# High times high and low part in one 512-column matmul, with four accumulator banks

### Which function is being tuned?

```python
xn = layernorm(x)
q, k, v = xn @ Wq, xn @ Wk, xn @ Wv                      # [1024, 256] per row
weights = softmax(where(causal, q @ k.T / 16, -inf))     # [1024, 1024]
attention = weights @ v
p = sigmoid(xn @ expert_sel.T)                           # [1024, 16], top 4 kept, scaled to sum 1
experts = sum over the 4 chosen e of p_e * (relu(xn @ keys_e) @ values_e)
out = x + attention + experts
```

### Which lines change?

The high and the low part of the down weights, and of V, now lie side by side, and one 512-column matmul with the high part of the other operand makes both products; the two halves go into the two halves of a whole PSUM bank. The third matmul (low times high, 256 columns) adds to the second half. So each of four token tiles in flight has a bank of its own, and VectorE adds the two halves to the residual in two instructions, one after the other. The small jobs lose their two banks and share the two of the scores, outside the start (where they also use two accumulator banks). A scores job of steps 0 to 3 of a row takes one bank, of steps 4 to 7 both. Before each use of a bank TensorE waits for the last user of that bank. The order of work of rows 1 to 15 is written as a table; +, ++ and - mark work of the next row, of the one after it and of the previous one.

```diff
+ROW = """
+S0 E0 A-7 R-3 Q2 U1 I0 Q3 Z0 H1 L1 D0 T+0 PT0 U2 H2 L2 N+1 D1
+S1 E1 A0 V+0 U3 I1 V+1 Z1 H3 L3 D2 T+1 PT1 U4 H4 L4 N+2 D3
+S2 E2 A1 V+2 U5 I2 V+3 Z2 H5 L5 D4 T+2 PT2 U6 H6 L6 N+3 D5
+S3 E3 A2 V+4 U7 I3 V+5 Z3 H7 L7 D6 T+3 PT3 U8 H8 L8 D7 R0
+S4 E4 A3 R1 U9 I4 Z4 V+6 H9 L9 D8 V+7 U10 PT4 H10 L10 C+0 D9
+S5 E5 A4 C+1 U11 I5 Z5 H11 L11 C+2 D10 PT5 U12 H12 L12 C+3 D11
+S6 E6 A5 U13 I6 G+ Z6 Q+0 H13 L13 M++02 D12 PT6 U14 H14 L14 M++24 D13
+S7 E7 A6 U15 I7 Z7 Q+1 H15 L15 M++46 D14 PT7 U+0 H+0 L+0 M++68 D15 R2 N++0
+"""
...
-    return (2, 3, 0, 1)[n % 4] if job in START else n % 2
-
-
-def ring_before():
+    return (2, 3, 0, 1)[n % 4] if job in START else 2 + n % 2
+
+
+def scores_banks(r, i):
+
+    if i >= NT // 2:
+        return 2, 3
+    at = WORK.index(("S", r, i))
+    following = next(work for work in WORK[at:] if work in RING_NUMBER)
+    return 5 - ring_bank(following),
...
+def bank_before():
 
     before, at = {}, {}
-    for n, job in enumerate(RING):
-        before[job] = at.get(ring_bank(job))
-        at[ring_bank(job)] = n
+    for work in WORK:
+        banks = scores_banks(*work[1:]) if work[0] == "S" else (ring_bank(work),) if work in RING_NUMBER else ()
+        if banks:
+            before[work] = [at[b] for b in banks if b in at]
+            at.update((b, work) for b in banks)
     return before
 
 
-RING_BEFORE = ring_before()
+BANK_BEFORE = bank_before()
+ACC_JOB = max(n for n, job in enumerate(RING) if ring_bank(job) < 2)
...
-        dn_hi, dn_lo = (sb(f"dn_{s}", [P, HC, D], F32R) for s in ("hi", "lo"))
+        dn = sb("dn", [P, HC, 2, D], F32R)
...
-        v_hi, v_lo = (sb(f"v_{s}", [P, 2, NT, D], F32R) for s in ("hi", "lo"))
+        v = sb("v", [P, 2, NT, 2, D], F32R)
...
-        ps_ring = [psum(f"ps_ring{i}", [P, 512])[:] for i in range(2)] + [ps_s[:, i] for i in range(2)]
-        ps_acc = psum("ps_acc", [P, 2, 2, D])
+        ps_acc = psum("ps_acc", [P, 4, 2, D])
+        ps_ring = [ps_acc[:, 2 + i].rearrange("p a b -> p (a b)") for i in range(2)] + [ps_s[:, i] for i in range(2)]
...
+        def scores_of(r, i):
+            n, banks = key_split(i)
+            return ps_s[:, scores_banks(r, i)[0] - 2:scores_banks(r, i)[0] - 2 + banks, 0:n]
...
-                nc.vector.tensor_tensor(xs, ps_acc[:, k % 2], xs, ALU.add).then_inc(x_updates, 1)
+                both = ps_acc[:, k % 2 * 2:k % 2 * 2 + 2]
+                nc.vector.tensor_tensor(xs, both[:, :, 0], xs, ALU.add).then_inc(x_half, 1)
+                dve.wait_ge(x_half, NBLK * r + k + 1)
+                nc.vector.tensor_tensor(xs, both[:, :, 1], xs, ALU.add).then_inc(x_updates, 1)
...
+            def bank_free(work):
+                for user in BANK_BEFORE[work]:
+                    if user[0] == "S":
+                        pe.wait_ge(exp_done, NT * user[1] + user[2] + 1)
+                    else:
+                        pe.wait_ge(ring_free, job_done(*user))
+
             def ring(job):
                 kind, r, bank = job[0], job[1], ps_ring[ring_bank(job)]
-                if RING_BEFORE[job] is not None:
-                    pe.wait_ge(ring_free, RING_BEFORE[job] + 1)
+                bank_free(job)
                 if kind == "T":
...
             def scores(r, i):
                 if i % 4 == 0:
                     pe.wait_ge(ring_free, job_done("Q", r, 1 + i // 2))
-                if r or i:
-                    pe.wait_ge(exp_done, NT * r + i)
+                bank_free(("S", r, i))
                 n, banks = key_split(i)
                 qs = slice(i * P, (i + 1) * P)
                 for b in range(banks):
                     ks = slice(b * n, b * n + max(n, 256))
-                    ins = three(ps_s[:, b, 0:max(n, 256)],
+                    ins = three(ps_s[:, scores_banks(r, i)[b] - 2, 0:max(n, 256)],
                                 [(q_hi[:, c, qs], q_lo[:, c, qs],
                                   xt_hi[:, r % 2, c, ks], xt_lo[:, r % 2, c, ks]) for c in range(DC)])
                 ins.then_inc(scores_full, 1)
...
             def acc_free(r, k):
 
-                if (r, k) not in ((0, 0), (0, 1)):
+                if (r, k) in ((0, 0), (0, 1)):
+                    pe.wait_ge(ring_free, ACC_JOB + 1)
+                else:
                     pe.wait_ge(x_updates, NBLK * r + k - 1)
 
             def attend(r, i):
...
                 opens, closes = OPENER[r, k] == piece, CLOSER[r, k] == piece
                 if opens:
                     acc_free(r, k)
-                to = ps_acc[:, k % 2, i % 2]
+                to = ps_acc[:, i % 4]
                 for kt in range(i + 1):
-                    hi, lo, v_h, v_l = pt_hi[:, kt], pt_lo[:, kt], v_hi[:, r % 2, kt], v_lo[:, r % 2, kt]
-                    nc.tensor.matmul(to, hi, v_h, start=opens and kt == 0, stop=False, skip_group_check=True)
-                    nc.tensor.matmul(to, hi, v_l, start=False, stop=False, skip_group_check=True)
-                    ins = nc.tensor.matmul(to, lo, v_h, start=False, stop=closes and kt == i,
-                                           skip_group_check=True)
+                    nc.tensor.matmul(to, pt_hi[:, kt], v[:, r % 2, kt], start=opens_tile(piece, r, i) and kt == 0,
+                                     stop=False, skip_group_check=True)
+                    ins = nc.tensor.matmul(to[:, 1], pt_lo[:, kt], v[:, r % 2, kt, 0], start=False,
+                                           stop=closes and kt == i, skip_group_check=True)
...
                     for t in range(2):
                         ts = slice((2 * b + t) * P, (2 * b + t + 1) * P)
-                        to, hi, lo = ps_acc[:, b, t], h_hi[:, u % 2, ts], h_lo[:, u % 2, ts]
-                        nc.tensor.matmul(to, hi, dn_hi[:, hc], start=opens and t == 0, stop=False,
+                        to, hi, lo = ps_acc[:, 2 * b + t], h_hi[:, u % 2, ts], h_lo[:, u % 2, ts]
+                        nc.tensor.matmul(to, hi, dn[:, hc], start=opens_tile(piece, r, 2 * k + t), stop=False,
                                          skip_group_check=True)
-                        nc.tensor.matmul(to, hi, dn_lo[:, hc], start=False, stop=False,
-                                         skip_group_check=True)
-                        ins = nc.tensor.matmul(to, lo, dn_hi[:, hc], start=False, stop=closes,
+                        ins = nc.tensor.matmul(to[:, 1], lo, dn[:, hc, 0], start=False, stop=closes,
                                                skip_group_check=True)
...
```

More of the change, by code:

```diff
@@ L83, in first_row @@
     return work + unit(p, 0) + [("D", 0, 15), ("R", 0, 2), ("N", 2, 0)]
[L86 to L96, removed]
-def later_row(r):
[L101 to L148, removed]
@@ new lines, with pieces @@
+"""
+def pieces(text, r):
+    work = []
+    for token in text.split():
+        kind = "PT" if token.startswith("PT") else token[0]
+        rest = token[len(kind):]
+        at = r + rest.count("+") - rest.count("-")
+        number = rest.lstrip("+-")
+        if 0 <= at < NB:
+            if kind == "PT":
+                work += [("PT", at, int(number), j) for j in range(int(number) // 4 + 1)]
+            elif kind == "M":
+                work.append(("M", at, int(number[0]), int(number[1])))
+            else:
+                work.append((kind, at, int(number)) if number else (kind, at))
+    return work
@@ L151 @@
+def later_row(r):
+    return pieces(ROW, r) if r + 1 < NB else pieces(ROW + "A7 R3", r)
 START = [("X", 0), ("T", 0, 0), ("N", 0, 2), ("T", 0, 1), ("N", 0, 3), ("V", 0, 0), ("T", 0, 2), ("X", 1), ("V", 0, 1),
@@ L194, in pairs_of, with tiles_of @@
     return [(work[1], work[2] // UPH * 2 + b) for b in range(2)] if work[0] == "D" else []
-OPENER, CLOSER = {}, {}
+def tiles_of(work):
+    if work[0] == "A":
+        return [(work[1], work[2])]
+    return [(work[1], work[2] // UPH * 4 + t) for t in range(4)] if work[0] == "D" else []
+OPENER, CLOSER, TILE_OPENER = {}, {}, {}
 for work in WORK:
@@ L201 @@
         CLOSER[pair] = work
+    for tile in tiles_of(work):
+        TILE_OPENER.setdefault(tile, work)
 def wait_apart(engine, sem, value, passed):
@@ L285, in piece @@
         def piece(n):
[L287 to L291, removed]
+            if n < 2:
+                part = slice(n * HID, (n + 1) * HID)
+                return (up_lo[:].rearrange("p a b -> p (a b)")[:, part],
+                        up_hi[:].rearrange("p a b -> p (a b)")[:, part], up_raw[:, part])
+            part = slice((n - 2) * UPB, (n - 1) * UPB)
+            return dn[:, part, 1], dn[:, part, 0], dn_raw.rearrange("p (c n) -> p c n", c=HC)[:, part]
         ps_s = psum("ps_s", [P, 2, 512])
-        ps_ring = [psum(f"ps_ring{i}", [P, 512])[:] for i in range(2)] + [ps_s[:, i] for i in range(2)]
-        ps_acc = psum("ps_acc", [P, 2, 2, D])
+        ps_acc = psum("ps_acc", [P, 4, 2, D])
+        ps_ring = [ps_acc[:, 2 + i].rearrange("p a b -> p (a b)") for i in range(2)] + [ps_s[:, i] for i in range(2)]
```

(17 more changed lines are left out.)

### What does the profiler show before the change?

One profiled execution on the slowest core, in us unless ns is written; L12 is line 12 of the kernel. 1 busy time (PEld: TensorE's weight loads), 2 busy tenths in 40 slices (PEclk: granted clock), 3 DMA queues, 4 the chain that ended last, 5 costly groups with the idle time before them and its releaser, 6 DMA issues.

```text
span 1454.9 us, 24015 instructions
## 1 busy us (share of the span) xinstructions
PE 1426.2 (98%) x9496; PEld 1322.2 (91%) x9496; DVE 937.4 (64%) x2354; ACT 568.5 (39%) x1224; POOL 44.6 (3%) x42
## 2 busy tenths in 40 slices
PE   6799999999999999999999999999999999999998
PEld 5698999999999999999999999999999999999998
DVE  5566666666766667676666766667666666766554
ACT  3333433334433343433334333444333334343333
POOL 3000000000000000000000000000000000000000
PEclk9899999999999999999999999999999999999999
DMA  5416125251331624126151241613316141260510
GB/s 180 108 59 139 31 68 116 58 140 56 77 82 59 147 59 100 48 65 141 59 125 51 70 108 59 140 59 78 77 59 147 59 107 41 69 136 30 125 37 16
DMA packets 91265, 123.08 MB, mean 85 GB/s; under 512 B 4881, under 2 KB 58129, under 8 KB 91153
## 3 DMA queue, kind: packets, MB, share of 16 engines
q1 hardware_dynamic: 91152, 121.54, 33.5%
HBM read 103.69 MB, written 17.83 MB: 84 GB/s over the span
## 4 chain that ended last, share of the span: by engine, by line
PE 96%; DVE 2%; ACT 1%; issue 0%; DMA 0%; DVEq 0%
PE ps_acc L824 8%; PE ps_acc L820 8%; PE ps_acc L822 8%; PE ps_u L716 8%; PE ps_u L717 8%; PE ps_u L718 8%; PE ps_s L718 5%; PE ps_s L716 5%; PE ps_s L717 5%; PE ps_acc L787 5%; PE ps_acc L789 5%; PE ps_acc L788 5%; PE ps_ring L737 4%; PE ps_ring L717 4%; PE ps_ring L716 4%; PE ps_ring L718 4%
## 5 line engine op out<-in xcount | busy, mean ns | idle before, releaser
L824 PE MATMUL ps_acc<-dn_hi,h_lo 128*128 128x256 f32 x1024 | 289.6, 283 | 0.0
L820 PE MATMUL ps_acc<-dn_hi,h_hi 128*128 128x256 f32 x1024 | 289.2, 282 | 0.0
L822 PE MATMUL ps_acc<-dn_lo,h_hi 128*128 128x256 f32 x1024 | 288.9, 282 | 0.0
L620 DVE TENSOR_TENSOR h_lo<-hid,h_hi 128x512 fp32r<-128x512 f32 x256 | 177.3, 693 | 137.2 <-ACT h_hi L478 128.0
L614 DVE SCALAR_TENSOR_TENSOR hid<-ps_u,gates 128x512 f32<-128x512 f32 x256 | 176.4, 689 | 100.4 <-PE ps_u L718 97.0
L478 ACT ACTIVATE h_hi<-hid 128x512 fp32r<-128x512 f32 x256 | 161.4, 630 | 202.0 <-DVE hid L614 202.0
L504 ACT ACTIVATE prob<-ps_s,neg_max 128x128 f32<-128x128 f32 (+7 forms) x128 | 95.0, 742 | 330.1 <-DVE neg_max L639 330.1
L716 PE MATMUL ps_u<-xt_hi,up_hi 128*128 128x512 f32 x512 | 203.6, 398 | 0.0
L717 PE MATMUL ps_u<-xt_lo,up_hi 128*128 128x512 f32 x512 | 201.0, 393 | 0.0
L718 PE MATMUL ps_u<-xt_hi,up_lo 128*128 128x512 f32 x512 | 200.4, 391 | 0.0
L820 PEld LDWEIGHTS ps_acc<-dn_hi,h_hi 128*128 128x128 f32 x1024 | 194.9, 190 | 5.5 <-DVE h_lo L620 0.5
(11 more groups left out here) (95 smaller groups left out, 2425.4 us busy)
## 6 DMA issues: line engine op xcount, KB each, us to landing
gates<-gate_scratch SPq DMA_DIRECT2D x128, 512.0 KB, 12.1
xres<-in_x SPq DMA_DIRECT2D x64, 256.0 KB, 2.8
out<-xres SPq DMA_DIRECT2D x64, 256.0 KB, 3.3
xp<-in_x SPq DMA_DIRECT2D x15, 1024.0 KB, 5.8
gates<-in_keys SPq DMA_DIRECT2D x1, 1024.0 KB, 8.4
gates<-in_values SPq DMA_DIRECT2D x1, 1024.0 KB, 10.9
gate_scratch<-gate_t SPq DMA_DIRECT2D x16, 64.0 KB, 1.5
xp<-in_x SPq DMA_DIRECT2D x1, 768.0 KB, 5.0
```

The source lines that it names most:

```text
L620: nc.vector.tensor_tensor(h_lo[:, u % 2], hid[:, u % 2], h_hi[:, u % 2].bitcast(F32), ALU.subtract).then_inc(h_low, 1)
L820: nc.tensor.matmul(to, hi, dn_hi[:, hc], start=opens and t == 0, stop=False, skip_group_check=True)
L822: nc.tensor.matmul(to, hi, dn_lo[:, hc], start=False, stop=False, skip_group_check=True)
L824: ins = nc.tensor.matmul(to, lo, dn_hi[:, hc], start=False, stop=closes, skip_group_check=True)
```

### How fast was the old version?

| | before |
|---|---|
| median of 3 executions | 1455.15 us (1454.9 to 1456.35) |
| the profiled execution's own time, its span | 1456.71 us, 1454.9 us |
| TensorE matmuls (PE) | busy 1426.2 us (98%), 9496 |
| VectorE (DVE) | busy 937.4 us (64%), 2354 |
| ScalarE (ACT) | busy 568.5 us (39%), 1224 |
| chain that ended last | PE 96%, DVE 2%, ACT 1% |
| PE busy in 0 to 20, 20 to 40, 40 to 60 us | 11.48, 12.62, 14.39 us |
| PE busy in 60 to 80, 80 to 100, 100 to 130 us | 17.66, 19.23, 29.61 us |
| granted clock in 20 to 40, 40 to 60 us | 0.81, 0.77 |
| DVE, adding accumulators to the residual (L627) | 688 ns each, 64 times |
| longest wait of PE for probabilities (L737 for ACT, L511) | 2.4 us, 6 times, 8.4 us in all |

### What happened to the run time?

New time over old: 1.0249, so slower.

| | before | after |
|---|---|---|
| median | 1455.75 us (1454.9 to 1457.03, 4 runs) | 1493.41 us (1490.75 to 1494.38, 4 runs) |
| the profiled execution's own time, its span | 1456.71 us, 1454.9 us | 1490.75 us, 1489.0 us |
| TensorE matmuls | 9496 | 7896 |

The kernel is slower: the ratio is 1.0249, with an interval of [1.0235, 1.0262]. The profiled execution of after is the shortest of its four: its mean granted clock is 0.993, and the other three, with 0.990 to 0.991, took 1493.15 to 1494.38 us.

A forecast was written before the change was run, and what follows sets the result against it. TensorE was taken to set the time, busy in all but 0.03 of 1230 us. The terms 1455.2 - 13.5 + 0.7 + 9 + 1.5 were summed to about 1452; predicted 1451.5 us, range 1443.5 to 1460.

The forecast's parts named there:

- The second addition: VectorE: 64 more residual additions of about 0.69 us, off the path but for about 0.7 us at the end.
- The saving of the merged matmul: Down and P times V matmuls on TensorE: 7 to 10 ns less a pair, 11 to 16 us, say 13.5.
- The first row: Row 0: five scores waits of 1 to 1.7 us, two-bank waits and one V job's wait add about 9 us.
- The later rows: Rows 1 to 15: up and down jobs, 2.8 us together, mostly cover shared-bank waits; 1.5 us allowed for all.
- The strongest way to the other side: 15 later rows: step 4 transposes and two-bank scores cost 12 us, not 1.5; 1462 us; slower by over 0.2%: 0.25.

### Why was the prediction wrong?

The forecast was 1451.5 us, slightly faster. The kernel took 1493.4 us.

**The main cause.** The second addition apart, which is worth some 2 to 4 us, both parts of the loss come from the banks. With four accumulator banks the small jobs have to share the two score banks. TensorE then waits for ScalarE and VectorE to empty a bank, and the order that limits these waits leaves too little work ahead of the turned probabilities. Two of the measured steps show it, in profiled spans. The new order alone, with the old banks, took 1469.3 us against 1454.9: 14.4 us. Shared banks with the second addition on top took 1499.1 us: 29.8 us more. The merge then gave back 10.1 us, which ends at the 1489.0 us of the changed kernel: 14.4 + 29.8 - 10.1 = 34.1. About 1.0 us of the 29.8 and of the 10.1 is one longer wait for a DMA at the start of the profile between them. With the order of before on the shared banks the kernel took 1725.3 us, so the new order is the cheaper way to pay for them.

**The saving of the merged matmul: the mechanism was right.** The forecast read it as 7 to 10 ns for each of 1,600 pairs, 13.5 us in all. With nothing else changed the merge took 12.6 us off the span, 7.9 ns a pair. Beside shared banks it was worth 9 to 10 us by the spans, and 0.56 us a later row where it had been 0.81: a down job is shorter, so it covers less of a wait that does not get shorter. In one row (row 8) the waits at the scores of step 5, the transposes of step 5, the gates' transpose and the second transposes job of step 7, by the distances between the starts of matmuls, came to 0.17 us more with merged matmuls than with split ones.

The Trainium skill, page "TensorE: Matmul & The Clock Gate", section "Wait — 56ns, not 53.3ns?", gives a fixed cost of about 2.5 ns for each warm matmul beside its columns. By that the merge would be worth 4 us, an estimate from that page; the runs here, on float32 operands split in two, show 7.9 ns, and the measurement decides.

**The first row: right in kind, too small.** Its order is not changed. The forecast named scores that wait behind the transposes in their bank, and a V job behind the exponential of step 4, for 9 us. Shared banks (with the second addition) made the first row 14.5 us longer (103.2 to 117.7 us). TensorE's idle time in it rose by 11.4 us, and by the trace's clock records its clock was below full for 3.8 us longer; the forecast had no term for the clock, and how the 3.1 us beside the idle time divide is not shown. In the changed kernel the V job waited 2.2 us for the exponential. The scores of step 6, behind two transposes jobs that ScalarE and VectorE both have to empty, waited 2.6 us, where 1.7 us was the most that was allowed for one such wait.

**The later rows: this step failed.** The forecast said that an up and a down job, 2.8 us, mostly cover a shared bank, and allowed 1.5 us for all waits of 15 rows. The runs show 14.0 us for the banks with the second addition (12.9 in 14 rows and 1.1 in the last), though each wait is small: in a later row of the changed kernel 0.36 us at the scores of step 5, behind the step 4 transposes that have one down job behind them, and 0.35 at the gates' transpose, which waits for the exponential of step 6 because these scores take both banks. The kernel had been bound by TensorE with 0.03 us idle in 1230 us, so nothing absorbed them.

**What the forecast left out: the reordering.** It had no term for the new order, which alone cost 14.4 us. It looked at what stands between transposes and the next scores, which had grown, and not at what stands between scores and their own transposes, which had shrunk. In step 5 that was two up jobs, two down jobs and one P times V job, and became one, one and one: from the end of the scores 7.4 us of other work before, 4.5 us after. The softmax between them did not fit, since its reciprocal on VectorE stood behind the gating of up job 11, whose matmuls TensorE finished only later: 0.69 us of wait in each of 15 rows (0.65 with the new order alone, which explains most of its 0.81 us a row). With that one reciprocal moved ahead the wait went, a later row fell from 89.37 to 88.46 us, and the kernel took 1479.8 us. In the last row, without the small jobs of a next one, the transposes waited at five of eight steps (0.2 to 0.7 us), and the new order alone made it 3.1 us longer.

**The second addition: right in kind.** It was called off the path but for 0.7 us. Without it the span was 1.6 us and the median 3.5 us shorter, with 0.7 us in the last row, and the intervals of the two ratios overlap.

**The strongest way to the other side** was named as waits behind the step 4 transposes and behind the scores that take two banks, 0.8 us in each later row, 12 us in all. That was the right place and nearly the right size: the banks with the second addition cost 0.92 us a row (12.9 in 14). But it ended at 1462 us, since the order, 0.81 us more a row, was in neither sum and the first row stood at 9 us in both. In all a later row lost about 2 us (89.37 - 88.20, and the 0.81 us that the merge saves).

**The addition itself.** The terms of the forecast, 1455.2 - 13.5 + 0.7 + 9 + 1.5, come to 1452.9 us, not to 1452 or the 1451.5 that was predicted, and the other side to 1463.4 and not 1462. Neither slip matters beside a miss of 42 us.

The sum with the measured terms, in spans: 1454.9, less 12.6 for the merge, 2.5 given back where it meets shared banks, 14.4 for the order, 29.8 for banks and second addition: 1489.0 us. Without the longer DMA wait in the profile between them the two terms are 3.5 and 28.8, with the same sum.

What stays open is how the 29.8 us divide between the shared banks and the second addition exactly. The run without the addition bounds the latter to some 2 to 4 us beside merged matmuls. So the banks alone cost some 25 to 27 us of the 28.8, an estimate from these two runs.

### What carries over to other kernels?

A merge that needs more accumulator banks is paid for by whoever gives them up. Before making it, list for every job that loses its bank what the engine does between the release it now needs and its start, and compare that with the full chain through the other engines, queue position included. Where TensorE has no idle time at all, 2 us of small waits in a row of 88 us outweigh 1,600 saved matmul starts. And when an order is changed to cover one wait, look at the distances it shortens: moving one reciprocal of 0.15 us ahead of a job that was itself waiting was worth 0.9 us in each row.

The Trainium skill, page "PSUM — Partial Sum Buffer", section "The four PSUM rules", says that one matmul's output stays within one bank, 512 columns of fp32. The traces agree in that no output here is wider than 128x512; so a merge to 512 columns always takes a whole bank for one tile.

### What did the runs show of the hardware?

Merging two 256-column matmuls with the same weights into one of 512 saves 7.9 ns of TensorE's time (12.6 us over 1,600 pairs), with the 1,600 weight loads that go already hidden. Six matmuls of 512 columns take 1.38 us, and a pair of 512 and 256 takes 0.35 us (1.39 us for four).

TensorE's clock also fell far from the start in a run with many waits. With the old order on shared banks, the granted clock was 0.83 from 965 to 975 us, right around the wait of one row's step 6 scores, and by the trace's clock records it was below full speed for 116 us of the 1723.5 us span (20 us in the changed kernel ahead of 80 us, and none from there until 1.1 us before the end); 0.83 is a mean of the two levels, 2.4 and 1.2 GHz. In the changed kernel, whose waits in the later rows are below 0.7 us each, it stayed at 1.00 from 130 to 1360 us.

The same waits did not always bring the clock down. In the first row of the changed kernel TensorE waited 2.65 us for the low part of the transposes and stayed at 1.00 from 100 to 130 us. With the reciprocal of step 5 moved in the later rows alone, the same wait stood in the same place of the first row, and the granted clock was 0.89 in that stretch: the scores and the down job behind the wait took 6.77 us where they took 3.97 at full clock, and the first row was 2.8 us longer. A difference of this size in one profile is no effect of the change until the clock of both has been compared.
